# Decoder layer on eight cores: scores by one row quarter at a time, matmuls on zeros between the stages, feed-forward weight preparation moved

**Trace summary.** One profiled execution on the slowest core, in us unless ns is written; L12 is line 12 of the kernel. 1 busy time (PEld: TensorE's weight loads), 2 busy tenths in 40 slices (PEclk: granted clock), 3 DMA queues, 4 the chain that ended last, 5 costly groups with the idle time before them and its releaser, 6 DMA issues.

```text
span 193.1 us, 5276 instructions; the slowest of 8 cores (186.6 to 193.1 us)
## 1 busy us (share of the span) xinstructions
PE 146.5 (76%) x2098; PEld 126.4 (65%) x2098; DVE 88.6 (46%) x185; ACT 51.5 (27%) x91; POOL 58.9 (30%) x66
## 2 busy tenths in 40 slices
PE   6989967989746540168242999698999999999970
PEld 2657745759535530157232888586888999999970
DVE  1356542133476348613987423304044464355553
ACT  3260230203443160313292220222212332214210
POOL 6130820422084408002689600001010233205402
PEclk9998885556886555555655555555557888889996
DMA  4999992000000000000000000000000000000101
GB/s 89 268 273 356 300 250 72 3 3 0 5 2 0 0 0 2 0 3 3 0 0 3 3 0 3 3 0 3 3 0 3 3 0 0 3 0 24 34 0 56
DMA packets 5592, 8.56 MB, mean 44 GB/s; under 512 B 544, under 2 KB 4416, under 8 KB 5568
## 3 DMA queue, kind: packets, MB, share of 16 engines
q1 hardware_dynamic: 5216, 7.65, 13.5%
q0 software_dynamic: 208, 0.56, 1.2%
q10 hardware_dynamic: 144, 0.02, 0.2%
HBM read 7.67 MB, written 0.56 MB: 43 GB/s over the span
## 4 chain that ended last, share of the span: by engine, by line
PE 65%; DVE 17%; issue 9%; DMA 3%; ACT 3%; DVEq 1%; SPq 1%; POOLq 0%; ACTq 0%
PE pv L1164 11%; PE scores L1132 7%; PE chain L1005 5%; PE max_scores L1094 5%; DVE q_heads L744 4%; PE chain L1007 4%; PE chain L1006 4%; DMA small_inputs<-in_small 3%; PE max_scores L1005 3%; PE max_scores L1006 3%; PE max_scores L1007 3%; DVE rot L717 2%; PE scores L1005 2%; PE scores L1006 2%; PE scores L1140 2%
## 5 line engine op out<-in xcount | busy, mean ns | idle before, releaser
L443 POOL TENSOR_TENSOR rstd<-rstd,minus_half 128x1 f32<-128x1 f32 x12 | 7.1, 589 | 62.7 <-DVE rstd L811 62.7
L1164 PE MATMUL pv<-values,probs 128*64 128x64 f32 x384 | 22.3, 298 | 3.2 <-issue 2.0
L1164 PEld LDWEIGHTS pv<-values,probs 128*64 128x64 f32 x384 | 19.9, 205 | 5.1 <-issue 4.6
L576 ACT ACTIVATE probs<-scores 128x512 f32<-128x512 f32 x24 | 13.2, 595 | 34.3 <-PE scores L1140 34.3
L1094 PE MATMUL max_scores<-ctx_k,q_heads 32*128 32x64 f16 x288 | 8.8, 236 | 14.0 <-DVE q_heads L744 14.0
L755 DVE TENSOR_REDUCE maxima<-max_scores 128x8 f32<-128x512 f32 x16 | 10.3, 684 | 19.7 <-PE max_scores L1102 9.9
L1094 PEld LDWEIGHTS max_scores<-ctx_k,q_heads 32*128 32x128 f16 x288 | 7.9, 125 | 15.2 <-issue 15.2
L1132 PE MATMUL scores<-q_heads,ctx_k 32*64 32x256 f16 x192 | 13.6, 415 | 3.7 <-ACT probs L576 2.9
L449 POOL TENSOR_TENSOR self_w_then_hidden<-x_then_gates,self_w_then_hidden 128x512 fp32r<-128x512 f32 x7 | 9.0, 1287 | 14.6 <-ACT self_w_then_hidden L613 14.6
L797 DVE TENSOR_TENSOR stream<-chain,stream 128x256 f32<-128x256 f32 x11 | 4.6, 424 | 18.8 <-PE chain L1007 18.6
L583 ACT ACTIVATE attn_t_hi<-chain 128x256 fp32r<-128x256 f32 x8 | 3.1, 384 | 30.7 <-PE chain L1175 30.7
(11 more groups left out here) (187 smaller groups left out, 417.6 us busy)
## 6 DMA issues: line engine op xcount, KB each, us to landing
probs<-in_late_w SPq DMA_DIRECT2D x2, 512.0 KB, 11.4
wg_loaded<-in_f_wg SPq DMA_DIRECT2D x1, 1024.0 KB, 14.9
wu_loaded<-in_f_wu SPq DMA_DIRECT2D x1, 1024.0 KB, 20.0
wd_loaded<-in_f_wd SPq DMA_DIRECT2D x2, 512.0 KB, 20.5
x_then_gates<-in_x_T SPq DMA_DIRECT2D x2, 256.0 KB, 5.3
stream<-in_x_tok SPq DMA_DIRECT2D x1, 512.0 KB, 12.6
cos_sin<-cos_sin_table POOLq DMA_DIRECT2D x1, 512.0 KB, 10.1
out<-stream SPq DMA_DIRECT2D x4, 128.0 KB, 1.7
```

Of the source, the lines that this page charges most:

```text
L443: nc.gpsimd.tensor_tensor(rstd[:, t, pr:pr + 1], rstd[:, t, pr:pr + 1], minus_half[:], ALU.pow).then_inc(L.rstd, 1)
L576: nc.scalar.activation(to, scored, ACT.Exp).then_inc(L.exp, 1)
L1164: last = nc.tensor.matmul(psO[pr][(h % 2) * SEQ:(h % 2 + 1) * SEQ, col:col + VW], PT[pr][:, bass.ts(h, SEQ)], vb(L, t)[:, pr, h * L.VS:h * ...
```

**Timings so far.**

| | before |
|---|---|
| time, median of 3 runs (lowest to highest) | 194.41 us (193.45 to 195.11) |
| profiled execution: its own time, and the span of its slowest core | 194.62 us, 193.1 us |
| spans of the eight cores | 186.6 to 193.1 us |
| busy: TensorE, VectorE, ScalarE, GpSimd | 146.5, 88.6, 51.5, 58.9 us |
| chain that ended last, by engine | TensorE 65%, VectorE 17%, issue 9% |
| granted TensorE clock, 10 to 30 us / 30 to 46 / 57 to 81 | 0.83 / 0.50 / 0.54 |
| granted TensorE clock, 99 to 122 us / 122 to 147 / 147 to 187 | 0.50 / 0.52 / 0.87 |
| TensorE busy, 99 to 122 us / 147 to 187 | 18.82 of 23 us / 40 of 40 us |
| DMA share, 10 to 20 us / 20 to 30 / 30 to 40 | 1.00 / 0.95 / 0.05 |

**Task.**

```python
# x (64, 64, 256), ctx (64, 64, 128), pos (64, 64, 2)
def self_attn(x):                       # 16 heads of 16
    s = einsum('bhqd,bhkd->bhqk', q, k) / sqrt(16)
    s = where(causal, -inf, s) - slopes * abs(i - j)
    return (softmax(s) @ v).merged @ Wo.T + bo
def cross_attn(x, ctx):                 # 32 heads of 8
    q, k = rope(x @ Wq, pos), rope((ctx @ Wkv)[k half], pos)
    return (softmax(q @ k.T / sqrt(8)) @ v).merged @ Wout + bout
def ffn(x):                             # 256 -> 1024 -> 256
    return (silu(x @ w_gate.T) * (x @ w_up.T)) @ w_down.T
x = layernorm(x + self_attn(x))
x = layernorm(x + cross_attn(x, ctx))
x = layernorm(x + ffn(x))
```

**Change tried.**

- In `max_scores` and `scores` the loop over the two row quarters is now the outer one: all matmuls of the first quarter (one bank) come before those of the second, and each bank's semaphore is raised when that bank is done. Number and shape of the matmuls stay.
- `fill` issues matmuls of 128x128 zeros with 128x512 zeros into a bank whose contents are not needed, at 27 places between the warm-up and the feed-forward, 2 to 10 at a time. In some places a wait stands ahead of it, for the bank's last reader.
- On GpSimd the remainders of `wg` and half of those of `wu` move ahead, into self-attention; those of `wd0` and the other half of `wu` come once the first maxima of cross-attention are reduced, and that of `wd1` after the queries of group 1 have been spread over heads. ScalarE's high parts move likewise.
- SyncE issues the load of `wg` after the second maxima of self-attention, then the late weights and `wu` after group 0's maxima, and `wd` after group 1's.
- In cross-attention two `attend` calls go ahead of `scores(C, 1, 0)`.

```diff
+        sp.wait_ge(S.mx, 2)
+        load_ffn("wg")
+        sp.wait_ge(S.mx, S.STEPS)
         load_late(1)
-        load_ffn("wg")
         load_ffn("wu")
+        sp.wait_ge(S.mx, S.STEPS * NT)
         for i in range(2):
             load_ffn_down(i)
...
     # gpsimd
         cw.split_low(pool, nc.gpsimd, "wv")
         pool.wait_ge(s_const, 16)
+        fw.split_low(pool, nc.gpsimd, "wg", 0)
         out_bias(S, 0)
         out_bias(S, 1)
+        fw.split_low(pool, nc.gpsimd, "wg", 1)
+        fw.split_low(pool, nc.gpsimd, "wu", 0)
+        cw.split_low(pool, nc.gpsimd, "wq")
         by_cos(0)
-        cw.split_low(pool, nc.gpsimd, "wq")
...
         by_cos(2)
-        fw.split_low(pool, nc.gpsimd, "wg", 0)
         by_cos(3)
-        fw.split_low(pool, nc.gpsimd, "wg", 1)
-        for n in ("wu", "wd0", "wd1"):
-            for p in range(len(fw.pieces[n])):
-                fw.split_low(pool, nc.gpsimd, n, p)
+        pool.wait_ge(C.mx, 2)
+        fw.split_low(pool, nc.gpsimd, "wu", 1)
+        fw.split_low(pool, nc.gpsimd, "wd0")
+        pool.wait_ge(C.spread[1], 2 * len(C.spreads(1)))
+        fw.split_low(pool, nc.gpsimd, "wd1")
...
     # tensor
+        def fill(bank, n):
+            for _ in range(n):
+                nc.tensor.matmul(bank[:], zeros[:, 0:P], zeros[:], start=True, stop=True, skip_group_check=True)
...
     # max_scores
-            for i in range(IDX):
-                for q_part, k_part in ((0, 0), (0, 1), (1, 0)):
-                    for r, bank in zip((r0, r0 + 1), banks):
+            for r, bank in zip((r0, r0 + 1), banks):
+                for i in range(IDX):
+                    for q_part, k_part in ((0, 0), (0, 1), (1, 0)):
                         last = nc.tensor.matmul(bank[:, bass.ts(i, SEQ)], ...)
...
+                last.then_inc(L.mscore, 1)
...
     # scores
-            for n, (pr, c) in enumerate(...):
-                for k_part, q_part in ((0, 0), (0, 1), (1, 0)):
-                    for b, (r, bank) in itertools.product(range(2), zip((r0, r0 + 1), psX)):
+            for r, bank in zip((r0, r0 + 1), psX):
+                for n, (pr, c) in enumerate(...):
+                    for k_part, q_part in ((0, 0), (0, 1), (1, 0)):
+                        for b in range(2):
...
     # order on TensorE, self-attention
         scores(S, 0, 0)
         max_scores(S, 1, 0)
+        pe.wait_ge(S.vb, 2 * NT)
+        fill(psJ[1], 2)
         attend(S, 0, 0)
         attend(S, 0, 1)
+        fill(psJ[1], 2)
         scores(S, 0, 1)
+        fill(psJ[1], 2)
         max_scores(S, 1, 1)
+        fill(psJ[1], 2)
...
     # between self- and cross-attention
+        pe.wait_ge(S.exp, S.STEPS * NT)
+        fill(psX[1], 2)
         project_out(S, 0, 1)
         project_ctx_v(0)
+        fill(psX[1], 4)
         transpose_attn(S, 1, 0)
+        fill(psX[1], 4)
         transpose_input(S, C.xtr, 0)
+        fill(psX[1], 2)
         project_out(S, 1, 0)
         project_ctx_v(1)
+        fill(psX[1], 4)
         project_q(0)
+        fill(psX[1], 4)
         transpose_attn(S, 1, 1)
+        fill(psX[1], 3)
         project_out(S, 1, 1)
+        fill(psX[1], 10)
         max_scores(C, 0, 0)
...
     # cross-attention
         for i in range(C.PAIRS):
             scores(C, 0, i)
+            fill(psJ[1], 2)
             max_scores(C, 1, i)
             if i:
                 attend(C, 0, 2 * i - 2)
                 attend(C, 0, 2 * i - 1)
+        pe.wait_ge(C.mx, C.STEPS * NT)
+        fill(psM[1], 2)
         transpose_maxima(C, 1)
         transpose_attn(C, 0, 0)
-        scores(C, 1, 0)
         attend(C, 0, 6)
         attend(C, 0, 7)
+        scores(C, 1, 0)
+        fill(psM[1], 2)
         project_out(C, 0, 0)
         scores(C, 1, 1)
         attend(C, 1, 0)
         attend(C, 1, 1)
+        fill(psM[1], 2)
...
```

More of the change, by code:

```diff
@@ L391, in _ @@
             .then_inc(s_tok, 16)
+        sp.wait_ge(S.mx, 2)
+        waits_alone(sp)
+        load_ffn("wg")
+        sp.wait_ge(S.mx, S.STEPS)
+        waits_alone(sp)
         load_late(1)
-        load_ffn("wg")
         load_ffn("wu")
+        sp.wait_ge(S.mx, S.STEPS * NT)
+        waits_alone(sp)
         for i in range(2):
@@ L634, in _ @@
         cw.split_high(act, "wv")
+        fw.split_high(act, "wg", 0)
+        fw.split_high(act, "wg", 1)
         attn_high(S, 0, 0)
@@ L641, in _ @@
         probs(S, 1, 3)
+        fw.split_high(act, "wu", 0)
+        cw.split_high(act, "wq")
         rot_high(0)
-        for n in ("wq", "wo"):
-            cw.split_high(act, n)
+        cw.split_high(act, "wo")
         plain(1)
@@ L652, in _ @@
         place_v(1)
-        fw.split_high(act, "wg", 0)
         rot_high(2)
@@ L657, in _ @@
         plain(3)
-        fw.split_high(act, "wg", 1)
         rot_high(3)
-        fw.split_high(act, "wu", 0)
         spread_q(C, 1)
@@ L1088, in max_scores @@
             r0, col = 2 * pair % NR, IDX * (2 * pair // NR)
-            for i in range(IDX):
-                c, b, h = (col + i) // (BPT * L.G // 2), (col + i) // (L.G // 2) % BPT, i % (L.G // 2)
-                for q_part, k_part in ((0, 0), (0, 1), (1, 0)):
-                    for r, bank in zip((r0, r0 + 1), banks):
-                        rows = r_rows[r]
+            for r, bank in zip((r0, r0 + 1), banks):
+                rows = r_rows[r]
+                for i in range(IDX):
+                    c, b, h = (col + i) // (BPT * L.G // 2), (col + i) // (L.G // 2) % BPT, i % (L.G // 2)
+                    for q_part, k_part in ((0, 0), (0, 1), (1, 0)):
                         last = nc.tensor.matmul(bank[:, bass.ts(i, SEQ)], q[rows, q_part, c, b, bass.ts(h, P)],
@@ L1097, in max_scores @@
                                                 skip_group_check=True)
[L1098 to L1103, removed]
+                    if L is S:
+                        last = nc.tensor.matmul(bank[:, bass.ts(i, SEQ)], query_rows[rows],
+                                                key_rows[rows, c * BPT + b], start=False, stop=True,
                                                 skip_group_check=True)
-                        if i == IDX - 1:
-                            last.then_inc(L.mscore, 1)
+                last.then_inc(L.mscore, 1)
         def transpose_maxima(L, t):
@@ L1127, in scores @@
             cols = L.G * SEQ
-            for n, (pr, c) in enumerate(itertools.product(range(NP) if L is S else (2 * pair // NR,), range(EC))):
-                for k_part, q_part in ((0, 0), (0, 1), (1, 0)):
-                    for b, (r, bank) in itertools.product(range(2), zip((r0, r0 + 1), psX)):
[L1131 to L1137, removed]
+            for r, bank in zip((r0, r0 + 1), psX):
+                rows = r_rows[r]
+                for n, (pr, c) in enumerate(itertools.product(range(NP) if L is S else (2 * pair // NR,), range(EC))):
+                    for k_part, q_part in ((0, 0), (0, 1), (1, 0)):
+                        for b in range(2):
+                            b4 = 2 * pr + b
+                            nc.tensor.matmul(bank[b * SEQ:(b + 1) * SEQ, bass.ts(n, cols)],
+                                             keys[rows, k_part, c, i_chunk[b4]], q[rows, q_part, c, b4],
+                                             start=L is C and n == q_part == k_part == 0, stop=True,
+                                             skip_group_check=True)
+                    for h, b in itertools.product(range(L.G // 2), range(2)):
+                        b4 = 2 * pr + b
                         row = (c * BPT + b4) * (L.G // 2) + h
@@ L1142, in scores @@
                                                 start=False, stop=True, skip_group_check=True)
-                        if at + P == 512 and b:
-                            last.then_inc(L.xscore, 1)
+                last.then_inc(L.xscore, 1)
         def attend(L, t, k):
@@ L1233, in _ @@
         pe.wait_ge(s_zeros, 1)
-        for _ in range(NWARM):
-            nc.tensor.matmul(psO[0][:], zeros[:, 0:P], zeros[:], start=True, stop=True)
+        fill(psO[0], NWARM)
         pe.wait_ge(s_x[0], 16)
@@ L1287, in _ @@
         max_scores(C, 0, 2)
+        pe.wait_ge(C.plain, 2 * NT)
+        fill(psJ[1], 2)
         max_scores(C, 0, 3)
+        fill(psJ[1], 4)
         transpose_maxima(C, 0)
+        fill(psJ[1], 2)
         for i in range(C.PAIRS):
             scores(C, 0, i)
+            fill(psJ[1], 2)
             max_scores(C, 1, i)
```

**Effect.** Run time went up by 15.9%.

| | before | after |
|---|---|---|
| time, median (lowest to highest) | 194.76 us (193.45 to 196.21) | 225.82 us (224.88 to 226.94) |
| ratio, 95% interval | | 1.159 (1.149 to 1.169) |
| profiled execution: own time, span of its slowest core | 194.62, 193.1 us | 225.77, 224.1 us |
| start to first maxima of cross-attention | 81.57 us | 99.02 us |
| from there to first feed-forward matmul | 66.83 us | 82.73 us |

The kernel is 16% slower. The three stretches are read from the slowest core of each profile: 17 us are lost ahead of cross-attention, 16 us inside it, and the feed-forward gives 2 us back. By the medians of the eight cores it is 13 us ahead of cross-attention and 16 us inside it: the core that ended last was also the last to reach cross-attention.

A forecast was written before the change was run, and what follows sets the result against it. From the first scores to the feed-forward, TensorE was taken to bound the kernel, mostly at 1.2 GHz. The terms -4 -7 -3 +4 +6 -1.5, about -6 us, gave 188.5 us, between 180 and 197.

The forecast's parts named there:

- if the zeros keep the clock up: Cross-attention: a pair of `attend` calls falls from 1.98 to 1.30 us, up to 7 us; projections between them perhaps 3.
- the serial order: Self-attention calls already at the higher clock lose about 1 us each without two quarters at once, 4 in all.
- gives back: Score matmuls gain nothing: without two quarters at once they take about twice the columns' time, which the doubled clock returns.
- The slowest core counts: Cores differ in how long they hold the clock, and the slowest one decides the time; no size given.
- The remainders beside the spread: Three spreads of the queries over heads run undisturbed by remainders of `wu` and `wd`: about 4 us off the chain.
- The zeros: Of 73 added matmuls some 32 stand where TensorE has work: at most 10 us, counted as 6.
- Earlier banks: One bank finished half a call earlier shortens waits for maxima and exponentials by 1 to 2 us.
- The feed-forward: Behind the attention stretch, it already has the higher clock and is full: little change expected.
- The sum: Whole kernel: -4 -7 -3 +4 +6 -1.5, about -6 us, so 188.5 us.
- The other side: Zeros don't lift cross-attention's clock, scores take twice as long, near 17 us more, ending near 205 us; slower with 0.18.

**Why the prediction was wrong.**

**The main cause.** The new order takes away the overlap of two row quarters, and the clock that was to make up for it did not come. With the loop order alone changed, the kernel took 216.8 us instead of 194.4; with the order alone undone in the changed kernel, 199.9 instead of 225.8. A call of the maxima in cross-attention, 48 matmuls of 64 columns, takes 1.39 us when they alternate between two quarters and 2.45 us when one quarter follows the other, both at a granted clock of 0.50 (1.2 GHz); a call of the scores grew from 1.85 to 2.92 us. There are 16 such calls in cross-attention and 8 in self-attention; with the order alone cross-attention grew by 14.5 us and the part ahead of it by 9.9. That the pairs overlap can be read from the zeros: at the same clock, 8 matmuls on zeros of 512 columns each took 3.53 us in the run with 8 zeros a step, which is 55 ns for 64 columns. So 51 ns is about the pace of one matmul after the other, and 29 ns is not. The Trainium skill, page "TensorEngine Tiling (Array Packing)", Key Properties, says that different tiles can load weights and multiply in parallel. This case's traces agree, with 29 against 51 ns a matmul.

**The step that failed: "if the zeros keep the clock up".** The prediction took this condition as met and valued it at 10 us (7 on `attend`, 3 on projections), and priced the serial order at 4 us under it. None of the rows it named supported it. The profile before had the opposite in plain sight: from 106.5 to 111.6 us TensorE was busy without a gap, and the clock was 0.50 all along. Being busy with these matmuls was not enough there, so whether two zeros a step would change that was open. In the changed kernel the step was at 0.50 and took 8.24 us. With zeros alone, scores in pairs, the step was still at 0.50 and grew from 5.14 to 6.12 us. Only with 8 zeros and pairs was it at 0.81. With 8 zeros and single quarters the clock rose for a while and fell again. Over the whole kernel TensorE was busy with `attend` for 22.3 us before and 21.4 after: 0.9 us came of the 7.

**A raised clock gave no gain either.** At a granted clock of 1.00 a call of the maxima by one quarter took 1.39 us, the same as in pairs at 0.50. The prediction said that the doubled clock "gives back" what the order takes, which is right only at the full clock, and it left nothing to win on the score matmuls. The `attend` row that it priced the raised clock by (1.30 us) was at 0.81, and at 0.81 a call by one quarter would take about 1.7 us (an estimate, 1.39 us divided by 0.81). The gain had to come from the other matmuls, and it had to pay for the zeros. With pairs kept and the clock lifted to 0.81 by 8 zeros a step, `attend` did fall, to 16.5 us over the whole kernel, yet the kernel took 195.2 us, no better than before.

**The slowest core counts.** The prediction said so, and this held. In the changed kernel two cores were at 0.96 and 1.00 from 150 to 175 us and took 73 us for cross-attention; the other six took 82 to 83. Even the two took longer than the 66.8 us of the slowest core before. With pairs and 8 zeros a step, two cores of one die were at 0.88 to 0.90 over the whole kernel in three of four executions and ended at 181 to 184 us, but the other six took 191.5 to 194.

**The remainders beside the spread.** The prediction counted 4 us from a spread of the queries that would no longer meet GpSimd's remainders. It still took 5.22 us (5.55 before; 1.28 when GpSimd is idle). Only GpSimd's stream had been read, not what feeds it: each remainder waits for ScalarE's high part, and ScalarE came to the high part of `wu` at 116.85 us, 1.5 us ahead of the spread. With the moves alone the kernel took 196.0 us instead of 194.4; the ratio is 1.005 (1.001 to 1.010).

**The zeros.** Counted at 6 us; alone they cost 3.0 us net. A pair cost 0.96 us at the low clock, not 0.70 as in the row taken from a stretch at a higher clock. Part of that came back where the clock was higher than before, in self-attention and in the second half of cross-attention.

**Earlier banks.** Counted at 1.5 us of shorter waits. TensorE's waits for exponentials over the whole kernel are 4.1 us after (2.9 + 1.2) and 4.0 before (2.9 + 1.1), so nothing shows there. Its waits for the maxima did fall, from 6.3 us (3.5 + 2.8) to 3.8 with the order alone and to 0.7 in the changed kernel, but the calls of the maxima ahead of these waits had grown by 1 us each, and the zeros stand there too, so that less was left to wait for. What the earlier bank was worth by itself is not shown.

**The feed-forward.** Little change was expected, as it "already has the higher clock". It had a mean of 0.87 before and 0.99 after, and took 2.4 us less; with the order alone it took 2.3 us less. Why its clock was higher there is open.

**The sum.** The prediction's terms add up to -5.5 us. By medians the order costs 22.4 us, the zeros 3.0 and the moves 1.6, each alone: 27.0 of the 31.1 us. The other 4 appear only together: the order costs 26 us on top of zeros and moves. That fits zeros that return less clock when the scores run singly: in the second half of cross-attention the slowest core was at 0.70 with the zeros alone (125 to 150 us) and at 0.50 in the changed kernel (150 to 175 us). But no run isolates those 4 us.

**The other side.** The way to a slower kernel was named and was the right one, but priced at 205 us. It counted 12 calls at 1.46 us; 24 calls grew, those in cross-attention by about 1.06 us each. And 205 is the forecast of 188.5 plus 17, so it kept the 4 us from the spread and the 10 us from a raised clock, which the condition of this case rules out at least in cross-attention; without these 10 its own terms come to about 216 us. It was also given too little weight: it was the case that the rows described, and the one forecast was the case that still had to be brought about.

**What to carry to other kernels.**

Before giving up a parallelism that the trace shows working (29 ns instead of 51 ns a matmul), show that the thing which is to pay for it happens: first put in the filler alone and read the granted clock of that very stretch, on the slowest core. A trade of this overlap for clock needs the full doubling to break even, and in this kernel it could not win on the matmuls that it changed. When work is moved in one engine's stream to avoid a collision, look at the engine that feeds it as well: in-order streams put the moved work back where its input becomes ready.

**What the runs showed of the hardware that was not expected.**

- TensorE busy without a gap stayed at 0.50 for over 20 us: with the order alone it was busy for all 21.0 us from 119 to 140 us. With scores in pairs, 2 full-width matmuls on zeros in 6.12 us left the clock at 0.50, and 8 in 5.51 us went with 0.81.
- The granted clock has a steady value of 0.81 beside 0.50 and 1.00: in the steps with 8 zeros and pairs, and in the feed-forward of the kernel before from 148 to 172 us.
- Zeros that lift the clock cost about as much as they return: 195.2 us with 8 a step, scores in pairs and the moves in place, against 195.0 for the kernel before.
- Three spreads on VectorE, 1.28 us alone, took 5.2 to 5.6 us in every run read here, and GpSimd worked on remainders beside them each time.
